# ViT tower on 8 cores: first expert products as three passes of rounded parts, with the weights split on GpSimd during attention

## The chip, the cores and the metric

One Trainium2 chip. The kernel is one program on all 8 cores; each core computes 4 of the 32 images, and the cores do not talk to each other. The time is device microseconds of the slowest core. The change is measured against the kernel before on the same chip.

## The reference, cut to what matters

```python
h = patches @ W_proj + b_proj                  # 64 patches of an image, 192 features
h = concat([cls_tok, h])                       # 65 tokens, all f32
h = h + attention(layernorm(h))                # 12 heads of 64, causal, softmax, W_O, b_O
x2 = layernorm(h)
w, idx = gate(x2)                              # sigmoid scores, 2 of 4 groups, 2 of 8 experts
h1 = einsum('td,eid->tei', x2, w1)             # "first products": 8 experts, 128 hidden
h3 = einsum('td,eid->tei', x2, w3)
y = einsum('tei,edi,te->td', silu(h1) * h3, w2, cw)
z = silu(x2 @ sw1.T) * (x2 @ sw3.T) @ sw2.T    # shared expert
out = h + y + z
```

The output must agree with this f32 computation.

## The kernel before

A core has 256 patch tokens in two tiles of 128 (t = 0, 1; two images each). The class token sees only itself under the causal mask and is the same for all images, so its row is computed once, beside the tiles: as column 128 (`CLS`) of the transposed x2, and by sums on GpSimd. Features are split into 128 (suffix `_a`) and 64 (suffix `_d`, held twice, in the upper and the lower rows, so that two products of 64 rows can run side by side on TensorE).

The order of work is written out by hand, engine by engine, with semaphores between the engines. Each engine takes its own instructions in that order, and a wait holds all that stands behind it.

- **Start.** SyncE issues the loads: pixels first (`pix0`, `pix1`), then `wqk`, `wv`, `wo`, `wffn` (three groups of three experts, group 0 holding the shared one), `w2`. TensorE embeds the patches; VectorE and GpSimd compute the deviation (`deviation` L724, the power on GpSimd in `inverse_deviation` L218), VectorE normalises, TensorE turns the tile, ScalarE copies it to `x_a` and `x_d` (`keep_x1` L609), VectorE makes the shifted tokens `xs_a`, `xs_d` (L741).
- **Attention.** Four units (tile, half of the heads): queries and keys, scores, softmax, turned probabilities, `attend(t)` (L434) into PSUM, copies of z by ScalarE and VectorE (`keep_z` L649, L771), `project(t)` (L450). The class token's value row goes through W_O as a sum of broadcasts on GpSimd, `osum` (L254 to L266), which `class_output` on TensorE (L461) adds to all rows. On VectorE, `class_output`, `class_deviation` and `class_normalise` (L885 to L887) stand ahead of `keep_h1(0)` and of the copy of z of tile 1; `class_normalise` waits for GpSimd's power of `c_mv`.
- **Experts.** `FFN` (L159) lists eight steps n: the shared expert with experts 1 and 2 for tile 0 and class (n = 0) and for tile 1 (n = 1), then experts 3 to 8, one for each step, with all 257 columns. `hidden_a(n)` and `hidden_d(n)` are the first products into two PSUM banks; ScalarE takes silu of one, VectorE multiplies (`product(n)` L832) into `hid`. From n = 4 on, `hidden_a(n)` waits for product n - 4 to free its banks. Between products 0 and 1 VectorE computes the routing (`route` L795), whose last result is `g_w`. `down(c, t)` (L508) multiplies by `w2`, and `add_down` (L840) adds with the weight from `g_w`.
- **Class token's experts.** GpSimd (L276 to L293) scales the class column of `hid` by its routing weights (`hidc`), multiplies `w2` by it and adds up the nine results, in two groups: experts 0 to 5 and then 6 to 8. TensorE's `class_down` (L520) sums this over the partitions, ahead of the last two down products.

Of the kernel before, what the change touches and what calls it, by code (L numbers as in the profile page):

```python
# [5 lines left out]
F32 = mybir.dt.float32  # L6
F32R = mybir.dt.float32r
# [5 lines left out]
P = 128  # L13
# [7 lines left out]
def vit_tower(nc, first, second, rows, rows_b, w_qk, w_v, w_o, w_ffn, w_2, out):  # L21
# [25 lines left out]
    with ExitStack() as ctx:  # L47
        def sb(name, shape, dt=F32):
            return ctx.enter_context(nc.sbuf_tensor(name, shape, dt))
# [7 lines left out]
        def bank(n):  # L57
# [18 lines left out]


# [20 lines left out]
        x2_a, x2_d = (sb(n, [P, TC]) for n in ("x2_a", "x2_d"))  # L98
        silu = sb("silu", [P, 3, HH * (P + 1)])
        hid = sb("hid", [P, NE, TC])  # L100
# [47 lines left out]
            "z_done", "z_act", "z_dve", "wo_done", "xn2_done", "x2_turned", "x2_act", "x2_dve", "cxb_done"))  # L148
        gate_done, gate_exp, gate_step = (sem(n) for n in ("gate_done", "gate_exp", "gate_step"))
# [10 lines left out]
            (c, 1, 0, TC, b) for c, b in ((3, 2), (4, 4), (5, 6), (6, 0), (7, 2), (8, 4))]  # L160
        NGS = 16


        def down_bank(c, t):
            return bank((6 + NT * c + t) % 8)
# [44 lines left out]
        def _(pool):  # L210
# [55 lines left out]
            nc.gpsimd.tensor_tensor(osum[0:1, 0], osum[0:1, 0], bo_row[:], ALU.add).then_inc(osum_done, 1)  # L266
            inverse_deviation(c_mv[:, 1, 1:2], c_step, 9)
# [5 lines left out]
            nc.gpsimd.tensor_copy(cxb[:, 1, :], x2_d[:, CLS:CLS + 1].to_broadcast([P, P])).then_inc(cxb_done, 1)  # L273


            pool.wait_ge(d_w2, 16)  # L276
            for c0, c1, prod in ((0, 6, 5), (6, NE, 8)):
                pool.wait_ge(f_prod, prod)
                pool.wait_ge(gate_step, NGS)
                r0 = max(c0, 1)  # L280
                if c0 == 0:
                    nc.gpsimd.tensor_copy(hidc[:, 0:1], hid[:, 0:1, CLS])  # L282
                step(nc.gpsimd.tensor_tensor(hidc[:, r0:c1], hid[:, r0:c1, CLS], g_w[:, 2, r0 - 1:c1 - 1], ALU.mult))
                step(nc.gpsimd.tensor_tensor(ysum[:, c0:c1], w2[:, c0:c1],  # L284
                                             hidc[:, c0:c1].unsqueeze(2).to_broadcast([P, c1 - c0, D]), ALU.mult))
                if c0 == 0:
# [3 lines left out]
                else:  # L290
                    step(nc.gpsimd.tensor_tensor(ysum[:, 6], ysum[:, 6], ysum[:, 7], ALU.add))
                    step(nc.gpsimd.tensor_tensor(ysum[:, 6], ysum[:, 6], ysum[:, 8], ALU.add))
                    nc.gpsimd.tensor_tensor(ysum[:, 0], ysum[:, 0], ysum[:, 6], ALU.add).then_inc(ysum_done, 1)  # L293

        @block.tensor
        def _(pe):
# [137 lines left out]
            def attend(t):  # L434
                b = (4, 6)[t]
# [12 lines left out]
                mm.then_inc(z_done, 1)  # L448

            def project(t):  # L450
                pe.wait_ge(z_act, t + 1)
                pe.wait_ge(z_dve, t + 1)
                if t == 0:
                    pe.wait_ge(d_o, 16)
                else:
                    pe.wait_ge(cout_kept, NT)
                for j in range(HP):
                    mm = pe.matmul(bank(2 + t)[:, 0:D], z[:, j, t, :], wo[:, j, :], start=(j == 0), stop=(j == HP - 1))  # L458
                mm.then_inc(wo_done, 1)
# [21 lines left out]
            def hidden_a(n):  # L481
                c0, count, x0, width, b = FFN[n]
                if n in (2, 3, 4, 5, 6, 7):

                    if n == 2:
                        pe.wait_ge(gate_exp, 1)
                    elif n >= 4:
                        pe.wait_ge(f_prod, n - 3)
                for i in range(count):
                    g, e = divmod(c0 + i, EG)  # L490
                    pe.wait_ge(d_ffn[g], 16)
                    for m in range(2):
# [115 lines left out]
        def _(act):  # L608
            def keep_x1(t):  # L609

                act.wait_ge(x1_turned, 2 * t + 1)
                nc.scalar.copy(x_a[:, t, :], bank((2, 0)[t])[:, 0:P]).then_inc(x1_act, 1)  # L612
                act.wait_ge(x1_dve, 2 * t + 1)
                nc.scalar.copy(x_d[:, t, :], bank((3, 1)[t])[0:DR, 0:P]).then_inc(x1_act, 1)
# [34 lines left out]
            def keep_z(t):  # L649
                act.wait_ge(z_done, t + 1)  # L650
                nc.scalar.copy(z[:, :, t, 0:NQ], bank((4, 6)[t])[:, 0:HF].rearrange("p (j c) -> p j c", c=NQ)  # L651
                               ).then_inc(z_act, 1)
# [13 lines left out]
            keep_h0(0)  # L666
            keep_h0(1)
            keep_x1(0)
            keep_qk(0)
            keep_x1(1)  # L670
# [22 lines left out]
            keep_z(1)  # L693
            act.wait_ge(x2_turned, 3)
            nc.scalar.copy(x2_a[:, 0:P + 1], bank(0)[:, 0:P + 1]).then_inc(x2_act, 1)  # L695
            act.wait_ge(x2_turned, 5)
            nc.scalar.copy(x2_a[:, P + 1:TC], bank(4)[:, 0:P]).then_inc(x2_act, 1)
            act.wait_ge(gate_done, 1)
# [7 lines left out]
        def _(dve):  # L706
# [64 lines left out]
            def keep_z(t):  # L771
                dve.wait_ge(z_done, t + 1)
                nc.vector.tensor_copy(z[:, :, t, NQ:P], bank((5, 7)[t])[:, 0:HF].rearrange("p (j c) -> p j c", c=NQ)
                                      ).then_inc(z_dve, 1)

# [89 lines left out]
            deviation(1, bank(1)[:, 0:D], mv1, stats1, ln1, 0)  # L865
            shifted_tokens(0)
# [21 lines left out]
            keep_h1(0, lambda: keep_z(1))  # L888
# [95 lines left out]
```

## Time and profile before

| | us |
|---|---|
| median of 3 runs | 66.73 (66.54 to 66.94) |
| the profiled execution | 66.5 |
| its span on the slowest core (core 6) | 64.7 |
| spans of the eight cores | 63.8 to 64.7 |
| TensorE busy | 59.3 (92% of the span) |
| VectorE busy | 34.9 (54%) |
| GpSimd busy | 22.6 (35%) |
| ScalarE busy | 21.1 (33%) |

All times of rows count from the start of the span. Matmuls are pipelined and their ends are modelled, so a busy TensorE is not one at its peak, and the distance from start to start is the better price of one. An f32 product shows as two records. The chain is followed back from the last instruction, at each step to what released it. Busy shares are averages over stages; what a stage waits for has to be read in the stage.

### The profile page before, as it was taken

The page shows a single profiled execution, that of the slowest core. Times are in us where ns is not written, and L with a number is a line of the kernel's source. Part 1 is how long each engine was busy: PE and PEld are TensorE (multiplying, and loading weights), DVE is VectorE, ACT ScalarE, POOL GpSimd, SP SyncE. Part 2 cuts the span into 40 slices and gives each one's busy share as a digit, 9 for nine tenths or more (in the row PEclk, how much of TensorE's full clock was granted, in tenths as well). Part 3 has the DMA queues.
Part 4 walks back from the last instruction along what each step waited for, and adds up shares of the span by engine and source line. Part 5 has one row for each costly group of instructions (what it writes and reads, how often), then busy time and mean ns, then how long its engine had stood idle before and what let it go on. Part 6 is the DMA issues. An engine that isn't in the chain of part 4 may idle for free.

```text
span 64.7 us, 1482 instructions; the slowest of 8 cores (63.8 to 64.7 us)
## 1 busy us (share of the span) xinstructions
PE 59.3 (92%) x573; PEld 47.1 (73%) x573; DVE 34.9 (54%) x110; ACT 21.1 (33%) x60; POOL 22.6 (35%) x52
## 2 busy tenths in 40 slices
PE   5999999699999999999999598999999999999830
PEld 1359779399879898564698496899867786999610
DVE  0440004952165569599675737310698901999860
ACT  0700001405695496747490201010860603300000
POOL 5582003240002999830003021500000089999400
PEclk9999999999999999999999999999999999999999
DMA  0799999999999960000000000000000000000003
GB/s 0 207 161 228 262 288 284 305 314 310 310 338 349 347 253 31 0 0 5 10 0 0 5 0 0 0 10 0 0 0 0 0 0 0 0 5 0 0 9 115
DMA packets 2187, 6.71 MB, mean 104 GB/s; under 512 B 250, under 2 KB 772, under 8 KB 2180
## 3 DMA queue, kind: packets, MB, share of 16 engines
q1 hardware_dynamic: 2168, 6.61, 34.0%
q8 instruction: 4, 0.07, 0.4%
q14 instruction: 3, 0.02, 0.1%
q10 hardware_dynamic: 12, 0.00, 0.0%
HBM read 6.42 MB, written 0.20 MB: 102 GB/s over the span
## 4 chain that ended last, share of the span: by engine, by line
PE 65%; POOL 13%; DVE 12%; issue 3%; ACT 2%; POOLq 1%; DVEq 0%
PE pair L299 8%; PE pair L458 6%; PE pair L352 5%; PE pair L335 5%; POOL ysum L284 5%; PE pair L494 5%; PE pair L363 4%; PE pair L343 4%; PE pair L305 4%; PE pair L318 4%; DVE hid L835 3%; PE pair L444 3%; PE pair L370 3%; POOL ysum L287 2%; PE pair L418 2%
## 5 line engine op out<-in xcount | busy, mean ns | idle before, releaser
L494 PE MATMUL pair<-x_a,wffn 128*128 128x257 f32 (+2 forms) x48 | 9.2, 338 | 0.4 <-ACT x_a L695 0.3
L494 PEld LDWEIGHTS pair<-x_a,wffn 128*128 128x128 f32 x48 | 7.1, 190 | 1.8 <-DVE hid L835 0.8
L517 PE MATMUL pair<-w,hid 128*128 128x192 f32 x36 | 6.3, 329 | 0.0
L220 POOL TENSOR_TENSOR mv<-mv,power 128x1 f32<-128x1 f32 x4 | 2.2, 550 | 11.7 <-DVE mv L731 11.7
L517 PEld LDWEIGHTS pair<-w,hid 128*128 128x128 f32 x36 | 5.8, 190 | 0.3 <-issue 0.3
L299 PE MATMUL pair<-const-bfloat16-1.0 128*128 128x512 bf16 x13 | 5.0, 551 | 0.8 <-PEq L973 0.8
L504 PE MATMUL pair<-x_d,wffn 64*128 64x257 f32 (+2 forms) x48 | 5.4, 344 | 0.0
L849 DVE SCALAR_TENSOR_TENSOR y_out<-pair,g_w,y_out 128x192 f32<-128x192 f32 x16 | 5.4, 410 | 0.0
L305 PE MATMUL pair<-pix 128*128 128x192 f32 x24 | 5.2, 363 | 0.0
L625 ACT ACTIVATE q<-pair,wqk 128x128 f32<-128x128 f32 x12 | 3.5, 364 | 4.9 <-PE pair L354 4.9
L835 DVE TENSOR_TENSOR hid<-pair,silu 128x257 f32<-128x257 f32 (+2 forms) x8 | 3.5, 454 | 3.1 <-ACT silu L659 3.0
L305 PEld LDWEIGHTS pair<-pix 128*128 128x128 f32 x24 | 4.5, 211 | 0.8 <-DMA pix<-first 0.5
L458 PE MATMUL pair<-wo,z 128*128 128x192 f32 x24 | 4.3, 329 | 0.7 <-ACT z L651 0.7
L659 ACT ACTIVATE silu<-pair 128x257 f32<-128x257 f32 (+2 forms) x8 | 3.1, 405 | 5.3 <-PE pair L504 5.1
L504 PEld LDWEIGHTS pair<-x_d,wffn 64*128 64x128 f32 x48 | 4.0, 186 | 0.9 <-issue 0.7
L458 PEld LDWEIGHTS pair<-wo,z 128*128 128x128 f32 x24 | 3.8, 190 | 0.8 <-ACT z L651 0.8
L335 PE MATMUL pair<-x_a,wqk 128*128 128x128 f32 x24 | 3.6, 287 | 0.6 <-ACT x_a L612 0.6
L282 POOL COPY hidc<-hid 128x1 f32<-128x1 f32 x1 | 0.2, 188 | 10.5 <-DVE hid L835 10.5
L335 PEld LDWEIGHTS pair<-x_a,wqk 128*128 128x128 f32 x24 | 3.0, 191 | 1.1 <-DMA wqk<-w_qk 0.8
L352 PE MATMUL pair<-x_d,wqk 64*128 64x128 f32 x24 | 3.7, 289 | 0.0
L354 PE MATMUL pair<-xs_d,wqk 64*128 64x128 f32 x24 | 3.7, 289 | 0.0
L299 PEld LDWEIGHTS pair<-const-bfloat16-1.0 128*128 128x128 bf16 x13 | 1.5, 126 | 3.0 <-issue 2.7
(140 smaller groups left out, 110.5 us busy)
## 6 DMA issues: line engine op xcount, KB each, us to landing
wffn<-w_ffn SPq DMA_DIRECT2D x3, 576.0 KB, 10.8
wqk<-w_qk SPq DMA_DIRECT2D x2, 588.0 KB, 8.3
pix<-first SPq DMA_DIRECT2D x3, 320.0 KB, 5.5
w<-w SPq DMA_DIRECT2D x1, 864.0 KB, 13.4
wv<-w_v SPq DMA_DIRECT2D x1, 576.0 KB, 8.2
wo<-w_o SPq DMA_DIRECT2D x1, 576.0 KB, 9.0
pix<-second SPq DMA_DIRECT2D x2, 192.0 KB, 7.4
out<-y_out SPq DMA_DIRECT2D x2, 96.0 KB
```

The costliest lines, as they stand in the source:

```text
L299: pe.matmul(dst[:, 0:columns], warm, nc.const_aps.tensor(1.0, [P, columns], BF16), start=True, stop=True)
L305: mm = pe.matmul(bank(t)[:, 0:D], x, pix0[:, c, 0:D], start=(t == 0 and c == 0), stop=(c == KC - 1))
L335: pe.matmul(bank(b)[:, j * P:(j + 1) * P], wqk[:, half, j * P:(j + 1) * P], x_a[:, t, :], start=(j == 0), stop=False, skip_group_check=True)
L352: pe.matmul(bank(b)[:, j * P:(j + 1) * P], wqk[0:DR, half, c], x_d[:, t, :], start=False, stop=True, skip_group_check=True)
L354: mm = pe.matmul(bank(b + 1)[:, j * P:(j + 1) * P], wqk[DR:P, half, c], xs_d[DR:P, t, :], start=False, stop=True, skip_group_check=True)
L458: mm = pe.matmul(bank(2 + t)[:, 0:D], z[:, j, t, :], wo[:, j, :], start=(j == 0), stop=(j == HP - 1))
L494: pe.matmul(bank(b + m)[:, i * width:(i + 1) * width], wffn[:, g, w:w + P], x2_a[:, x0:x0 + width], start=(i == 0), stop=False, skip_group ...
L504: mm = pe.matmul(bank(b + m)[:, i * width:(i + 1) * width], wffn[rows, g, w:w + P], x2_d[rows, x0:x0 + width], start=False, stop=True, ski ...
L517: mm = pe.matmul(down_bank(c, t)[:, 0:D], hid[:, c, tile_columns(t)], w2[:, c, :], start=True, stop=True)
L625: ins = nc.scalar.activation(q[:, jj, t * P:(t + 1) * P], bank(4 + 2 * (n % 2))[:, j * P:(j + 1) * P], ACT.Identity, bias=bq[:, jj:jj + 1])
L835: nc.vector.tensor_tensor(hid[:, c0:c0 + count, x0:x0 + width], bank(b + 1)[:, 0:count * width].rearrange("p (e c) -> p e c", c=width), si ...
L849: ins = nc.vector.scalar_tensor_tensor(out=y_out[:, t, :], in0=src, scalar=g_w[:, t, c - 1:c], in1=y_out[:, t, :], op0=ALU.mult, op1=ALU.add)
```

## The change

- **Rounded parts.** The weights of experts 3 to 8 are split into `w_hi` (the weight in the type f32r) and `w_lo` (weight minus `w_hi`, as f32r), x2 into `xa_hi`, `xa_lo`, `xd_hi`, `xd_lo`. Each first product of these experts is now three matmuls of 258 columns of the f32r type (hi*hi, hi*lo, lo*hi) that add up in the same bank, in place of one f32 matmul of 257 columns. The lo*lo part is left out of the sum. Tiles are one column wider for that.
- **Who splits.** GpSimd splits the weights in six pieces of 384 columns right behind `osum`, ahead of the class token's power. ScalarE casts x2 to its hi parts behind the copies of `x2_a`, and GpSimd makes the lo parts.
- **Orders.** ScalarE copies `x_a` and `x_d` of tile 0 ahead of `h0` of tile 1; VectorE puts `shifted_tokens(0)` between the statistics and the deviation of tile 1. z of tile 1 is given over in two halves, in banks 6 and 4. Experts 3 and 4 swap banks (so do 7 and 8), and the wait for `gate_exp` moves from step 2 to step 3; the down products take the banks in the order in which they come free.
- **Class sum.** Three groups of three experts instead of six and three; the first needs only product 0 and `g_w`.

```diff
+        w_hi, w_lo = (sb(n, [P, 2, 3 * EG * P], F32R) for n in ("w_hi", "w_lo"))
+        xa_hi, xa_lo, xd_hi, xd_lo = (sb(n, [P, TC + 1], F32R) for n in ("xa_hi", "xa_lo", "xd_hi", "xd_lo"))
...
-            (c, 1, 0, TC, b) for c, b in ((3, 2), (4, 4), (5, 6), (6, 0), (7, 2), (8, 4))]
+            (c, 1, 0, TC + 1, b) for c, b in ((3, 4), (4, 2), (5, 6), (6, 0), (7, 4), (8, 2))]
+        Z_PARTS = [(0, slice(0, HP), 4), (1, slice(0, HH), 6), (1, slice(HH, HP), 4)]
...
-            return bank((6 + NT * c + t) % 8)
+            return bank((6, 7, 0, 1, 4, 5, 2, 3)[(NT * c + t) % 8])
...
             nc.gpsimd.tensor_tensor(osum[0:1, 0], osum[0:1, 0], bo_row[:], ALU.add).then_inc(osum_done, 1)
+            nc.gpsimd.memset(x2_a[:, TC:TC + 1], 0.0)
+            nc.gpsimd.memset(x2_d[:, TC:TC + 1], 0.0).then_inc(x2_pad, 1)
+            for g in range(2):
+                pool.wait_ge(d_ffn[g + 1], 16)
+                for m in range(3):
+                    c = slice(m * EG * P, (m + 1) * EG * P)
+                    step(nc.gpsimd.tensor_copy(w_hi[:, g, c], wffn[:, g + 1, c]))
+                    ins = nc.gpsimd.tensor_tensor(w_lo[:, g, c], wffn[:, g + 1, c], w_hi[:, g, c].bitcast(F32),
+                                                  ALU.subtract)
+                ins.then_inc(w_split, 1)
             inverse_deviation(c_mv[:, 1, 1:2], c_step, 9)
             inverse_deviation(mv2[:, 0, 1:2], ln2[0], 4)
...
+            pool.wait_ge(x2_hi, 1)
+            nc.gpsimd.tensor_tensor(xa_lo[:], x2_a[:], xa_hi[:].bitcast(F32), ALU.subtract).then_inc(x2_lo, 1)
+            pool.wait_ge(x2_hi, 2)
+            nc.gpsimd.tensor_tensor(xd_lo[:], x2_d[:], xd_hi[:].bitcast(F32), ALU.subtract).then_inc(x2_lo, 1)
...
-            for c0, c1, prod in ((0, 6, 5), (6, NE, 8)):
+            for c0, prod in ((0, 1), (3, 5), (6, 8)):
+                c1 = c0 + 3
                 pool.wait_ge(f_prod, prod)
-                pool.wait_ge(gate_step, NGS)
...
+                    b = 4 if t == 0 else 6 - 2 * half
                     pe.wait_ge(pt_kept, 2 * t + half + 1)
+                    if t == 1 and half == 1:
+                        mm.then_inc(z_done, 1)
...
-                    if n == 2:
+                    if n == 3:
                         pe.wait_ge(gate_exp, 1)
...
+                    pe.wait_ge(w_split, g)
+                    pe.wait_ge(x2_lo, 1)
+                    for m in range(2):
+                        w = slice((2 * e + m) * P, (2 * e + m + 1) * P)
+                        dst = bank(b + m)[:, 0:width]
+                        pe.matmul(dst, w_hi[:, g - 1, w], xa_hi[:], start=True, stop=False, skip_group_check=True)
+                        pe.matmul(dst, w_hi[:, g - 1, w], xa_lo[:], start=False, stop=False, skip_group_check=True)
+                        pe.matmul(dst, w_lo[:, g - 1, w], xa_hi[:], start=False, stop=False, skip_group_check=True)
...
+                    pe.wait_ge(x2_lo, 2)
+                    for wt, xt in ((w_hi, xd_hi), (w_hi, xd_lo), (w_lo, xd_hi)):
+                        for m in range(2):
+                            rows = slice(m * DR, (m + 1) * DR)
+                            mm = pe.matmul(bank(b + m)[:, 0:width], wt[rows, g - 1, w], xt[rows, :], start=False,
+                                           stop=(wt is w_lo), skip_group_check=True)
...
             keep_h0(0)
+            keep_x1_a(0)
+            keep_x1_d(0)
             keep_h0(1)
-            keep_x1(0)
...
+            nc.scalar.copy(xa_hi[:], x2_a[:]).then_inc(x2_hi, 1)
+            act.wait_ge(x2_dve, 2)
+            nc.scalar.copy(xd_hi[:], x2_d[:]).then_inc(x2_hi, 1)
...
-            deviation(1, bank(1)[:, 0:D], mv1, stats1, ln1, 0)
-            shifted_tokens(0)
+            deviation(1, bank(1)[:, 0:D], mv1, stats1, ln1, 0, lambda: shifted_tokens(0))
...
-            keep_h1(0, lambda: keep_z(1))
+            keep_h1(0, keep_z_of_tile_1)
```

GpSimd between the class value sum (`osum`) and the experts, before; `c_mv` is the class tokens' deviation, `mv` that of a tile:

```order
L265 TENSOR_TENSOR osum<-osum 128x192
L266 TENSOR_TENSOR osum<-osum,bo_row 1x192
L220 TENSOR_TENSOR c_mv<-c_mv,power 4x1
L220 TENSOR_TENSOR mv<-mv,power 128x1 x2
L271 COPY cxb<-x_a 128x128
```

The same place after the change (five more pairs of cast and subtraction stand where the dots are):

```order
L272 TENSOR_TENSOR osum<-osum,bo_row 1x192
L274 MEMSET x_a 128x1
L275 MEMSET x_d 128x1
L280 CAST w_hi<-wffn 128x384
L281 TENSOR_TENSOR w_lo<-wffn,w_hi 128x384
...
L226 TENSOR_TENSOR c_mv<-c_mv,power 4x1
L226 TENSOR_TENSOR mv<-mv,power 128x1 x2
L288 COPY cxb<-x_a 128x128
```

Twelve instructions of 384 columns and two of one column now stand ahead of the class power.

VectorE behind that power, before (`c_xn` are the class tokens normalised, h<-pair,h is h1 of a tile):

```order
L715 TENSOR_SCALAR c_mv<-c_mv 4x1
L720 TENSOR_SCALAR c_xn<-c_h,c_mv 4x192
L721 TENSOR_SCALAR c_xn<-c_h,c_mv 4x64
L786 TENSOR_TENSOR h<-pair,h 128x192
L725 BN_STATS stats<-h 128x6
L773 COPY z<-pair 128x6x64
L729 BN_AGGR mv<-stats 128x2
```

And after:

```order
L777 TENSOR_SCALAR c_mv<-c_mv 4x1
L782 TENSOR_SCALAR c_xn<-c_h,c_mv 4x192
L783 TENSOR_SCALAR c_xn<-c_h,c_mv 4x64
L854 TENSOR_TENSOR h<-pair,h 128x192
L787 BN_STATS stats<-h 128x6
L836 COPY z<-pair 128x3x64 x2
L791 BN_AGGR mv<-stats 128x2
```

Only the copy of z of tile 1 changes, into two halves; all of it still stands behind the class normalisation.

GpSimd at the end of the kernel, before (`ysum` is the class sum, `w` is `w2`):

```order
L282 COPY hidc<-hid 128x1
L283 TENSOR_TENSOR hidc<-hid,g_w 128x5
L284 TENSOR_TENSOR ysum<-w,hidc 128x1152
L287 TENSOR_TENSOR ysum<-ysum 128x576
L288 TENSOR_TENSOR ysum<-ysum 128x192
L289 TENSOR_TENSOR ysum<-ysum 128x192
L283 TENSOR_TENSOR hidc<-hid,g_w 128x3
L284 TENSOR_TENSOR ysum<-w,hidc 128x576
```

And after:

```order
L302 COPY hidc<-hid 128x1
L305 TENSOR_TENSOR hidc<-hid,g_w 128x2
L306 TENSOR_TENSOR ysum<-w,hidc 128x576
L305 TENSOR_TENSOR hidc<-hid,g_w 128x3
L306 TENSOR_TENSOR ysum<-w,hidc 128x576
L309 TENSOR_TENSOR ysum<-ysum 128x576
L310 TENSOR_TENSOR ysum<-ysum 128x192
L311 TENSOR_TENSOR ysum<-ysum 128x192
```

The product over six experts is cut into two of three, and the first of these needs only experts 0 to 2.

## Rows read from the trace of the kernel before

**Rows 1.** The page: its head, its row of granted clock, its chain by engine.

```profile
span 64.7 us, 1482 instructions; the slowest of 8 cores (63.8 to 64.7 us)
...
PEclk9999999999999999999999999999999999999999
...
PE 65%; POOL 13%; DVE 12%; issue 3%; ACT 2%; POOLq 1%; DVEq 0%
```

**Rows 2.** The end of the chain: start us, us, engine, tile, line.

```profile
50.52 0.10 DVE g_w L829
...
52.29 2.12 POOL ysum L284
...
54.48 1.42 POOL ysum L287
...
60.79 0.59 PE pair L523 x2
```

**Rows 3.** Timeline: start us, us, engine, line, operation, count; experts 3 to 8.

```profile
50.00 0.53 DVE L835 TENSOR_TENSOR hid<-pair,silu 128x384 f32<-128x384 f32 x1
...
50.79 2.87 PE L494 MATMUL pair<-x_a,wffn 128*128 128x257 f32 x12
...
53.59 1.57 PE L504 MATMUL pair<-x_d,wffn 64*128 64x257 f32 x12
...
55.09 5.47 PE L517 MATMUL pair<-w,hid 128*128 128x192 f32 x32
...
56.49 4.63 DVE L849 SCALAR_TENSOR_TENSOR y_out<-pair,g_w,y_out 128x192 f32<-128x192 f32 x14
```

**Rows 4.** Timeline of the end of attention, with what ended an idle time.

```profile
27.54 0.58 POOL L266 TENSOR_TENSOR osum<-osum,bo_row 1x192 f32<-1x192 f32 x1
...
34.26 0.54 POOL L220 TENSOR_TENSOR c_mv<-c_mv,power 4x1 f32<-4x1 f32 x1 [6.15 <-DVE c_mv L715]
...
35.16 0.93 PE L444 MATMUL pair<-pt,v 64*64 64x64 f32 x48
35.35 0.34 DVE L786 TENSOR_TENSOR h<-pair,h 128x192 f32<-128x192 f32 x1
...
36.16 0.56 DVE L773 COPY z<-pair 128x384 f32<-128x384 f32 x1
...
36.82 2.19 PE L458 MATMUL pair<-wo,z 128*128 128x192 f32 x12 [0.73 <-ACT z L651]
```

**Rows 5.** Groups by form, GpSimd: forms, count, busy us, mean ns.

```profile
L287 POOL TENSOR_TENSOR ysum<-ysum 128x576 f32<-128x576 f32 x1 | 1.4, 1404 | 0.1
...
L284 POOL TENSOR_TENSOR ysum<-w,hidc 128x576 f32<-128x576 f32 x1 | 1.1, 1150 | 0.1
...
L264 POOL TENSOR_TENSOR osum<-osum 128x192 f32<-128x192 f32 x1 | 0.6, 589 | 0.1
...
L238 POOL CAST mask_b<-mask 128x195 bf16<-128x195 f32 x1 | 0.4, 351 | 0.1
...
L271 POOL COPY cxb<-x_a 128x128 f32<-128x128 f32 x1 | 0.3, 294 | 0.0
```

**Rows 6.** Timeline where VectorE's and GpSimd's two-input instructions meet.

```profile
21.02 0.80 DVE L767 TENSOR_TENSOR pn<-s,rsum 128x384 f32<-128x384 f32 x1
...
24.12 2.00 POOL L261 TENSOR_TENSOR osum<-osum 128x192 f32<-128x192 f32 x3
...
25.10 0.57 DVE L767 TENSOR_TENSOR pn<-s,rsum 128x384 f32<-128x384 f32 x1
```

**Rows 7.** Timeline of the first queries, ScalarE and TensorE's weight load.

```profile
12.31 0.27 ACT L612 COPY x_a<-pair 128x128 f32<-128x128 f32 x1
...
12.69 0.74 PEld L335 LDWEIGHTS pair<-x_a,wqk 128*128 128x128 f32 x6 [0.79 <-DMA wqk<-w_qk]
```

**Rows 8.** The chain in order of time, its first pieces.

```profile
0.78 4.00 PE pair L299 x9
4.78 1.28 PE pair L305 x4
```

More of the change, by code:

```diff
@@ L97, in vit_tower @@
         z = sb("z", [P, HP, NT, P])
-        x2_a, x2_d = (sb(n, [P, TC]) for n in ("x2_a", "x2_d"))
+        x2_a, x2_d = (sb(n, [P, TC + 1]) for n in ("x2_a", "x2_d"))
         silu = sb("silu", [P, 3, HH * (P + 1)])
-        hid = sb("hid", [P, NE, TC])
+        hid = sb("hid", [P, NE, TC + 1])
         stats1, stats2 = (sb(n, [P, NT, 6]) for n in ("stats1", "stats2"))
@@ L148, in vit_tower @@
             "z_done", "z_act", "z_dve", "wo_done", "xn2_done", "x2_turned", "x2_act", "x2_dve", "cxb_done"))
+        w_split, x2_hi, x2_lo, x2_pad = (sem(n) for n in ("w_split", "x2_hi", "x2_lo", "x2_pad"))
         gate_done, gate_exp, gate_step = (sem(n) for n in ("gate_done", "gate_exp", "gate_step"))
@@ L273, in _ @@
             nc.gpsimd.tensor_copy(cxb[:, 1, :], x2_d[:, CLS:CLS + 1].to_broadcast([P, P])).then_inc(cxb_done, 1)
+            pool.wait_ge(x2_hi, 1)
+            nc.gpsimd.tensor_tensor(xa_lo[:], x2_a[:], xa_hi[:].bitcast(F32), ALU.subtract).then_inc(x2_lo, 1)
+            pool.wait_ge(x2_hi, 2)
+            nc.gpsimd.tensor_tensor(xd_lo[:], x2_d[:], xd_hi[:].bitcast(F32), ALU.subtract).then_inc(x2_lo, 1)
             pool.wait_ge(d_w2, 16)
[L277 removed]
+            for c0, prod in ((0, 1), (3, 5), (6, 8)):
+                c1 = c0 + 3
                 pool.wait_ge(f_prod, prod)
[L279 to L280 removed]
                 if c0 == 0:
                     nc.gpsimd.tensor_copy(hidc[:, 0:1], hid[:, 0:1, CLS])
+                    pool.wait_ge(gate_step, NGS)
+                r0 = max(c0, 1)
                 step(nc.gpsimd.tensor_tensor(hidc[:, r0:c1], hid[:, r0:c1, CLS], g_w[:, 2, r0 - 1:c1 - 1], ALU.mult))
                 step(nc.gpsimd.tensor_tensor(ysum[:, c0:c1], w2[:, c0:c1],
[L285 to L286 removed]
+                                             hidc[:, c0:c1].unsqueeze(2).to_broadcast([P, 3, D]), ALU.mult))
+                if c0 == 3:
                     step(nc.gpsimd.tensor_tensor(ysum[:, 0:3], ysum[:, 0:3], ysum[:, 3:6], ALU.add))
@@ L289, in _ @@
                     step(nc.gpsimd.tensor_tensor(ysum[:, 0], ysum[:, 0], ysum[:, 2], ALU.add))
-                else:
+                elif c0 == 6:
                     step(nc.gpsimd.tensor_tensor(ysum[:, 6], ysum[:, 6], ysum[:, 7], ALU.add))
@@ L457, in project @@
                 for j in range(HP):
+                    if t == 1 and j == HH:
+                        pe.wait_ge(z_act, 3)
+                        pe.wait_ge(z_dve, 3)
                     mm = pe.matmul(bank(2 + t)[:, 0:D], z[:, j, t, :], wo[:, j, :], start=(j == 0), stop=(j == HP - 1))
@@ L488, in hidden_a @@
                         pe.wait_ge(f_prod, n - 3)
+                if n >= 2:
+                    g, e = divmod(c0, EG)
+                    pe.wait_ge(w_split, g)
[6 more added lines that the diff above has]
+                        pe.matmul(dst, w_lo[:, g - 1, w], xa_hi[:], start=False, stop=False, skip_group_check=True)
+                    return
                 for i in range(count):
@@ L498, in hidden_d @@
                 c0, count, x0, width, b = FFN[n]
+                if n >= 2:
+                    g, e = divmod(c0, EG)
+                    w = slice((2 * EG + e) * P, (2 * EG + e + 1) * P)
+                    pe.wait_ge(x2_lo, 2)
[4 more added lines that the diff above has]
+                                           stop=(wt is w_lo), skip_group_check=True)
+                    mm.then_inc(f_done, 1)
+                    return
                 for i in range(count):
@@ L608, in _, with keep_x1_a, keep_x1_d @@
         def _(act):
-            def keep_x1(t):
+            def keep_x1_a(t):
                 act.wait_ge(x1_turned, 2 * t + 1)
                 nc.scalar.copy(x_a[:, t, :], bank((2, 0)[t])[:, 0:P]).then_inc(x1_act, 1)
+            def keep_x1_d(t):
                 act.wait_ge(x1_dve, 2 * t + 1)
@@ L647, in keep_p, with keep_z @@
                 nc.scalar.copy(pt[:, u].rearrange("p j c -> p (j c)"), bank(u % 2)[:, 0:HF]).then_inc(pt_kept, 1)
-            def keep_z(t):
-                act.wait_ge(z_done, t + 1)
-                nc.scalar.copy(z[:, :, t, 0:NQ], bank((4, 6)[t])[:, 0:HF].rearrange("p (j c) -> p j c", c=NQ)
+            def keep_z(n):
+                act.wait_ge(z_done, n + 1)
+                t, j, b = Z_PARTS[n]
+                nc.scalar.copy(z[:, j, t, 0:NQ],
+                               bank(b)[:, j.start * NQ:j.stop * NQ].rearrange("p (j c) -> p j c", c=NQ)
                                ).then_inc(z_act, 1)
@@ L666, in _ @@
             keep_h0(0)
+            keep_x1_a(0)
+            keep_x1_d(0)
             keep_h0(1)
-            keep_x1(0)
             keep_qk(0)
-            keep_x1(1)
+            keep_x1_a(1)
+            keep_x1_d(1)
             keep_qk(1)
@@ L693, in _ @@
             keep_z(1)
+            keep_z(2)
             act.wait_ge(x2_turned, 3)
@@ L697, in _ @@
             nc.scalar.copy(x2_a[:, P + 1:TC], bank(4)[:, 0:P]).then_inc(x2_act, 1)
+            act.wait_ge(x2_act, 2)
+            act.wait_ge(x2_pad, 1)
+            nc.scalar.copy(xa_hi[:], x2_a[:]).then_inc(x2_hi, 1)
+            act.wait_ge(x2_dve, 2)
+            nc.scalar.copy(xd_hi[:], x2_d[:]).then_inc(x2_hi, 1)
             act.wait_ge(gate_done, 1)
@@ L769, in probabilities, with keep_z, keep_z_of_tile_1 @@
                                         ).then_inc(p_done, 1)
-            def keep_z(t):
-                dve.wait_ge(z_done, t + 1)
-                nc.vector.tensor_copy(z[:, :, t, NQ:P], bank((5, 7)[t])[:, 0:HF].rearrange("p (j c) -> p j c", c=NQ)
+            def keep_z(n):
+                dve.wait_ge(z_done, n + 1)
+                t, j, b = Z_PARTS[n]
+                nc.vector.tensor_copy(z[:, j, t, NQ:P],
+                                      bank(b + 1)[:, j.start * NQ:j.stop * NQ].rearrange("p (j c) -> p j c", c=NQ)
                                       ).then_inc(z_dve, 1)
+            def keep_z_of_tile_1():
+                keep_z(1)
+                keep_z(2)
             def class_output():
```

1 line of the change is left out of this document (removed).

## The prediction

> **What bounds the kernel now.** I read the page first, then the chain that ended last, then the order of time around the two places that the change touches. The profiled core is the slowest, with a span of 64.7 us; its execution took 66.5 us, so 1.8 us lie outside the span, and 66.5 is 0.23 us under the median of 66.73. The chain is 65% TensorE, and the rest is mostly GpSimd and VectorE [rows 1]. Three stretches matter.
>
> First, the end. The chain leaves TensorE when the routing weights are ready (g_w, 50.62), passes through the last hidden products and enters GpSimd, where the class tokens' second product is summed: ysum from 52.29 on, until TensorE can take it up at 60.79 [rows 2]. The rest of the block runs beside this and is only just as early: TensorE starts the down products at 55.09 (0.34 us for each of 16), VectorE adds them at 0.33 us each from about 56 on, and ends at 61.1 [rows 3]. So the end is set by two paths within half a microsecond, and a faster TensorE alone brings almost nothing.
>
> Second, the middle of attention. GpSimd finishes the class tokens' value sum at 28.12 and then has nothing until 34.26, when it takes one tiny power (0.54 us) for the class tokens' deviation. VectorE waits for that power, and behind that wait are queued the two class normalisations, h1 of tile 0 (35.35), its statistics, and the copy of z of tile 1 (36.16). TensorE's projection of tile 1 starts at 36.82, as soon as z is there [rows 4]. GpSimd looks idle here, but its queue feeds VectorE's, and VectorE's feeds TensorE's. This is the point to see: the idle share of GpSimd says nothing of how late its next small instruction may come.
>
> Third, the start: TensorE's first query product waits for x_a, which ScalarE copies after the copy of h0 of tile 1; the weight load behind it is put down to the DMA of wqk [rows 7].
>
> **Splitting the weights on GpSimd (added, on the path).** Twelve instructions of 128x384 are put between osum and the class power. The order of the code shows that nothing can pass them: an engine takes its queue in order. No row has this size or type, so I work the prices out from rows [rows 5]. The subtraction reads two whole inputs, like the osum and ysum additions: 0.59 us at 192 columns, 1.40 us at 576, so by the line between them 1.00 us at 384. Bounds: two thirds of the ysum product of 576 columns (1.15), 0.77 us; twice 0.59, 1.19 us. The cast is nearest to the mask's cast, 0.35 us at 195 columns, and the cxb copy, 0.29 at 128; their difference gives 0.85 ns a column, so 0.51 us. Bounds: 0.35, as if columns were free, and 0.69, all of it by column. Each subtraction also waits for its cast: 0.07 us between dependent GpSimd instructions [rows 2]. A pair is 1.58 us (1.19 to 1.95), six are 9.5 us (7.1 to 11.7).
>
> Both engines can hold each other up: a VectorE product of probabilities that met GpSimd's products for osum took 0.80 us, the next one 0.57, and that one met three GpSimd additions, which took 2.00 us together instead of the 1.8 of three at 0.59 [rows 5, 6]. Two such VectorE products (at 29.4 and 30.7) will meet the split: I add 0.3 us on GpSimd. Their delay on VectorE itself, up to 1 us, is hidden by more than a microsecond of slack before the projection's z.
>
> Sum: osum ends at 28.12, two one-column memsets 0.1, six pairs 9.5, meeting 0.3: GpSimd is free at 38.0 instead of standing ready at 34.26. The class power is **3.75 us late** (1.1 to 6.3). From there the old distances hold: power to start of z copy 1.9 us, and z is now copied in two halves, of which the first lets TensorE start (0.35 us, by the 0.34 of h1's 192 columns from PSUM, instead of 0.56) [rows 4]. The projection of tile 1 starts at 38.0 + 1.9 + 0.35 + 0.1 = 40.35 instead of 36.82, so the shift is **+3.5 us** (0.9 to 6.1). The second half copy is covered by the projection's first three products. What was hidden by cover before: TensorE's attend(1) (35.16 to 36.1) needs nothing of this and stays, so the whole shift is TensorE idle, about 4.2 us in one piece. All after it (turning x2, the shared expert, the gate) moves by the same amount, as each waits for the one before it; GpSimd has long been done by the time the power of tile 0 is due, so it is charged once.
>
> **Order at the start (moved).** ScalarE copies x_a before h0 of tile 1, and VectorE shifts the tokens before it finishes the deviation of tile 1. x_a can then be copied about 0.5 us earlier, but the weight load may be held by the landing of wqk [rows 7], so the gain lies between 0 and 0.5. The deviation of tile 1 comes about 0.6 us later on VectorE, which TensorE's first queries and keys (2.4 us) cover. I take **-0.3 us**.
>
> **Rounded parts (replaced).** Six f32 products of 257 columns now take 2.80 us (50.79 to 53.59), 0.47 each: four sweeps of 0.117, which is one column a cycle at 2.4 GHz. The paired 64-row ones take 1.50 us for three experts, 12 pair sweeps of 0.125 [rows 3]. As three sweeps a product the stage of three experts costs 2.1 + 1.1 = 3.2 us instead of 4.3. No row shows the rounded type; bounds are one sweep a pass, and the f32 price for each pass (a rival below). In the first three experts this brings nothing: experts 6 to 8 need the banks freed by the products of VectorE, and the one for expert 6 needs product(1), which ends at 50.53 behind the routing [rows 3]. In the second three it counts: down starts at 50.58 + 3.2 = 53.8 instead of 55.09, and VectorE's adds end near 59.8 instead of 61.1.
>
> The casts of x2 (two on ScalarE, two subtractions on GpSimd of about 0.7 us) lie in the 3 us in which both wait for the gate; covered. If that cover were gone they would cost 2.2 us. The new bank numbers only let expert 3 start without the gate's exp, which was no wait before.
>
> **Class sum in three groups.** The first three experts' product now runs as soon as g_w is there: 50.7 to 52.1. Then ysum of three experts (1.15 us instead of the 2.11 of six) starts at 52.45 instead of 52.29, and the addition behind it at 53.67 instead of 54.48 [rows 2]. The class product comes at 59.98 instead of 60.79. VectorE's adds are done by 59.8, so this is the later one: **-0.8 us** (0 if the sweeps bring nothing, since then the adds hold the end).
>
> **Sum:** +3.5 - 0.3 - 0.8 = +2.4 us, 66.5 + 2.4 = 68.9 in a profiled execution, 69.1 as a median.
>
> **Rival 1, the clock falls in the gap.** TensorE would sit idle for 4.2 us, longer than anything in this trace after its start. What a cold start does is in the rows: nine 512-column products took 4.00 us, 0.44 each or one column a cycle at 1.2 GHz, and four f32 records of 192 columns then took 0.32 us each, though the page's row of the granted clock prints its highest digit there too [rows 1, 8]; the projection's twelve such records take 2.19 us, 0.18 each [rows 4]. If the idle gap puts the engine back to the lower level, the projection alone costs 12 x 0.14 = 1.7 us more. At the start the low level lasted from 0.78 to past 6.06, 5.3 us, of which half would be lost: 2.6 us. I take 2.0: 71.1 us. Against it: no row of this trace shows a fall, and the gap could be shorter. The metric is the slowest of eight cores, and it is enough that one of them falls.
> The Trainium skill, "TensorE: Matmul & The Clock Gate", in "Why this matters for your kernels", asks for no long idle gaps between matmul bursts, since the array then returns to the lower clock. By that rule the sum would be 71.1, without it 69.1; no row of before has such a gap to judge it by.
>
> **Rival 2, the split fits.** It decides at the class power: if a pair took 1.01 us, six would end at 34.26 and nothing would shift; the time would be 66.73 - 0.3 - 0.8 = 65.6. For it: GpSimd has 6 us free. Against: even the lowest prices give 1.19 us a pair, which is +0.9 - 1.1, about no change. A faster result than that needs a price below all rows.
>
> **Rival 3, a rounded pass is more than one sweep.** With two sweeps a pass the experts' first products cost 1.5 times as much, 12.9 instead of 8.6 us, and all of it is on the path: 69.1 + 4.3 + 0.8 = 74 us; with four, over 85.
>
> **Numbers.** GpSimd late with the clock held: 0.50, 69.1 us, 67.3 to 70.9 (its full bounds, 66.5 to 71.6, need every price at one end). Late and the clock fallen: 0.38, about 71.1, from 69.5 to 73. Split fits or nearly: 0.07, 65.6 to 66.9. Sweeps: 0.05. The range 67.3 to 72.3 leaves out the last two and the upper end of the second. A measurement of this kernel can tell about 0.5% (0.33 us) from no change: faster 0.03, within 0.5% 0.04, slower 0.93.
>
> **What would show it.** Right: cast and subtraction pairs on GpSimd of about 1.6 us up to about 38; the class power right behind them; VectorE idle before its class normalisation by about 4 us; TensorE idle by about 4 us before the projection of tile 1; down products starting some 1.3 us sooner after g_w; class sum ending 9.3 instead of 10.1 us after g_w. The clock rival shows as f32 records of 192 columns at over 0.3 us in the projection. Wrong: GpSimd instructions of 384 columns well under 0.5 us, or a first product of three passes that is not shorter than the f32 one.

## The result, and the profile after

| | us |
|---|---|
| the changed kernel, median of 4 runs | 73.97 (71.89 to 75.98) |
| the kernel before, beside it, median of 4 | 66.64 (66.54 to 66.94) |
| ratio | 1.084, interval 1.072 to 1.096 |
| predicted | 69.1, range 67.3 to 72.3 |

The change makes the kernel slower, as predicted, but by 7.3 us and not by 2.4: the median lies 1.7 us above the range. The ratio compares only the two faster executions, 71.89 and 72.67 us (mean 72.28, 5.6 us above the kernel before and at the upper end of the range), while the median holds all four. The profiled execution took 71.89 us, the fastest of the four, so what its trace shows is the mild form. The page of its slowest core (5), its row of granted clock and its chain by engine, and the view of all cores:

```profile
span 70.1 us, 1556 instructions; the slowest of 8 cores (67.6 to 70.1 us)
...
PEclk9999999999999999999998555557999999999999
...
PE 53%; DMA 12%; POOL 11%; issue 8%; DVE 7%; SPq 3%; ACT 1%; POOLq 1%; DVEq 0%
```

```profile
core 0: 68.8 us, clock 0.975
core 1: 68.5 us, clock 0.966
core 2: 68.9 us, clock 0.946
core 3: 70.0 us, clock 0.951
core 4: 69.8 us, clock 0.951
core 5: 70.1 us, clock 0.927
core 6: 67.6 us, clock 0.975
core 7: 68.0 us, clock 0.969
```

In [rows 1] the clock's row has only nines; here five slices show 5. Every core has such a hole. Since there are two levels and the lower is half, 2 x (1 - mean) x span is the time at 1.2 GHz behind the start of the kernel, where the row shows its highest digit in both kernels: 3.4 us on cores 0 and 6, 10.2 us on core 5. In the other three executions the slowest core had 17.8, 17.6 and 10.2 us of it.

The end of attention on core 5, to be held against [rows 4] (timeline: start us, us, engine, line, operation, what ended an idle time):

```profile
26.33 0.58 POOL L272 TENSOR_TENSOR osum<-osum,bo_row 1x192 f32<-1x192 f32 x1
...
33.96 0.93 PE L469 MATMUL pair<-pt,v 64*64 64x64 f32 x48
...
35.80 0.99 POOL L281 TENSOR_TENSOR w_lo<-wffn,w_hi 128x384 fp32r<-128x384 f32 x1
36.75 0.54 POOL L226 TENSOR_TENSOR c_mv<-c_mv,power 4x1 f32<-4x1 f32 x1
37.32 0.37 DVE L782 TENSOR_SCALAR c_xn<-c_h,c_mv 4x192 f32<-4x192 f32 x1 [4.34 <-POOL c_mv L226]
...
38.49 0.60 DVE L836 COPY z<-pair 128x192 f32<-128x192 f32 x2
38.93 4.18 PE L486 MATMUL pair<-wo,z 128*128 128x192 f32 x12 [4.04 <-issue]
```

Read it from the top. GpSimd ends osum at 26.91 and comes to the class power at 36.75, 9.84 us later; before it was 6.14 (28.12 to 34.26). So the power is 3.70 us late. VectorE stands for 4.34 us before it, TensorE for 4.04 before the projection of tile 1 (3.96 to 4.08 on the eight cores). Then comes what the sum had not: the projection's twelve records take 4.18 us instead of 2.19, 0.35 each, the lower clock. By stretch, on the same core:

```profile
core 5: us, PE busy (x) PEld busy (x) DVE busy (x) ACT busy (x) POOL busy (x), PEclk, DMA share, GB/s
38.00:44.00 6.00, 4.91 (x16) 4.43 (x16) 2.69 (x11) 0.23 (x1) 0.55 (x1) 0.50 0.00 1
44.00:50.00 6.00, 5.91 (x39) 5.46 (x39) 1.37 (x6) 1.02 (x4) 2.27 (x5) 0.66 0.01 4
50.00:56.00 6.00, 5.65 (x56) 5.07 (x56) 3.66 (x15) 2.47 (x6) 0.63 (x2) 1.00 0.00 0
```

TensorE works through the stretch from 44 to 50 almost without a gap (5.91 of 6.00) and is still at 0.66. The instructions of the split, grouped by form, and the end of the kernel in the timeline:

```profile
L281 POOL TENSOR_TENSOR w_lo<-wffn,w_hi 128x384 fp32r<-128x384 f32 x6 | 6.0, 998 | 0.5
L280 POOL CAST w_hi<-wffn 128x384 fp32r<-128x384 f32 x6 | 3.7, 609 | 0.0
```

```profile
53.61 0.28 PE L525 MATMUL pair<-xa_lo,w_hi 128*128 128x258 f32 x1
...
53.73 0.28 PE L526 MATMUL pair<-xa_hi,w_lo 128*128 128x258 f32 x1
...
60.37 5.47 PE L567 MATMUL pair<-w,hid 128*128 128x192 f32 x32
...
66.15 0.59 PE L573 MATMUL pair<-ysum,ones 128*128 128x192 f32 x2 [0.32 <-POOL ysum L315]
```

The subtraction costs the 1.00 us that the line between two rows gave, the cast 0.5, and 0.83 twice where it met a VectorE product. Rounded passes of 258 columns start 0.12 us apart: one sweep each. The end is still closed by GpSimd's class sum.

### The profile page after: what moved, and what is told of

It reads as the page before. It is cut to its first block, busy times and chain, and to the rows that moved or that the text cites. A ratio compares the mean times of both kernels' runs of the same rounds, so it can differ in the third digit from the quotient of the medians.

```text
span 70.1 us, 1556 instructions; the slowest of 8 cores (67.6 to 70.1 us)
## 1 busy us (share of the span) xinstructions
PE 61.0 (87%) x597; PEld 50.0 (71%) x597; DVE 35.3 (50%) x111; ACT 22.0 (31%) x63; POOL 34.1 (49%) x70
## 4 chain that ended last, share of the span: by engine, by line
PE 53%; DMA 12%; POOL 11%; issue 8%; DVE 7%; SPq 3%; ACT 1%; POOLq 1%; DVEq 0%
DMA wqk<-w_qk 12%; PE pair L486 9%; PE pair L533 6%; POOL ysum L306 5%; PE pair L357 5%; PE pair L374 5%; PE pair L385 4%; PE pair L340 4%; PE pair L365 4%; PE pair L469 3%; PE pair L392 2%; POOL ysum L309 2%; PE pair L440 2%; SPq L191 2%; PE pair L554 1%
## 5 line engine op out<-in xcount | busy, mean ns | idle before, releaser
L486 PE MATMUL pair<-wo,z 128*128 128x192 f32 x24 | 6.3, 432 | 4.0 <-issue 4.0
L486 PEld LDWEIGHTS pair<-wo,z 128*128 128x128 f32 x24 | 5.6, 261 | 4.2 <-issue 4.2
L281 POOL TENSOR_TENSOR w_lo<-wffn,w_hi 128x384 fp32r<-128x384 f32 x6 | 6.0, 998 | 0.5
L533 PE MATMUL pair<-x_a,wffn 128*128 128x129 f32 (+1 forms) x24 | 4.5, 359 | 0.2 <-ACT x_a L752 0.2
L903 DVE TENSOR_TENSOR hid<-pair,silu 128x258 f32<-128x258 f32 (+2 forms) x8 | 3.3, 453 | 2.3 <-ACT silu L713 2.3
L713 ACT ACTIVATE silu<-pair 128x258 f32<-128x258 f32 (+2 forms) x8 | 3.1, 407 | 4.5 <-PE pair L545 4.5
L533 PEld LDWEIGHTS pair<-x_a,wffn 128*128 128x128 f32 x24 | 4.1, 262 | 0.3 <-ACT x_a L752 0.3
L524 PE MATMUL pair<-xa_hi,w_hi 128*128 128x258 f32 x12 | 3.7, 310 | 0.4 <-DVE hid L903 0.3
L280 POOL CAST w_hi<-wffn 128x384 fp32r<-128x384 f32 x6 | 3.7, 609 | 0.0
L683 ACT ACTIVATE k<-pair,wqk 128x128 f32<-128x128 f32 x12 | 3.6, 387 | 0.0
```

The source lines that it names most:

```text
L280: step(nc.gpsimd.tensor_copy(w_hi[:, g, c], wffn[:, g + 1, c]))
L281: ins = nc.gpsimd.tensor_tensor(w_lo[:, g, c], wffn[:, g + 1, c], w_hi[:, g, c].bitcast(F32), ALU.subtract)
L524: pe.matmul(dst, w_hi[:, g - 1, w], xa_hi[:], start=True, stop=False, skip_group_check=True)
```

## The experiments

No kernel here leaves out work of the reference; three add products or parts that nobody reads. Each is compared with runs of the kernel before on the same chip: median 66.68 us for the first four kernels, 66.55 for the last four.

**The split alone.** To the kernel before, only the split is added; its products stay f32.

```diff
 osum ... .then_inc(osum_done, 1)
+            for g in range(2):
+                pool.wait_ge(d_ffn[g + 1], 16)
+                for m in range(3):
...
+                    step(nc.gpsimd.tensor_copy(w_hi[:, g, c], wffn[:, g + 1, c]))
+                    ins = nc.gpsimd.tensor_tensor(w_lo[:, g, c], wffn[:, g + 1, c], w_hi[:, g, c].bitcast(F32),
+                                                  ALU.subtract)
```

> The kernel before with one part alone: the twelve GpSimd instructions that split the weights stand behind osum, and nothing reads what they make; products stay f32, orders as before. Theory (the queue of GpSimd and then the clock): the class power starts about 9.8 us behind the end of osum instead of 6.1, the projection of tile 1 starts 3.5 us later, TensorE idles some 4 us, and its granted clock falls to half on most cores; 66.6 + 3.5 = 70.1 us for the queue, and with the clock 72 to 76, spread from run to run. Rival (the loss and the low clock come from the passes of rounded parts or from the new orders): the clock stays at 1.00 and the time lies between 66.6 and 70.1.

Measured: 76.12 us (73.31 to 76.91). Core 1, the slowest of the profiled execution, clock 0.886:

```profile
PEclk9999999999999999999995555555559999999999
```

```profile
40.18 4.18 PE L468 MATMUL pair<-wo,z 128*128 128x192 f32 x12 [4.18 <-issue]
```

All 32 cores were at 0.976 or less. So these twelve instructions alone bring the whole loss, with no rounded product in the kernel. The rest of the change takes something back: on the cores whose clock was about 0.975, the median span is 69.5 us here (18 cores) and 68.0 in the changed kernel (9 cores).

**The changed kernel with TensorE kept busy in the gap.** Sixteen bf16 products of 512 columns on constants, into a bank that is free then.

```diff
             attend(1)
+            keep_warm(16, bank(0))
             project(1)
```

> The changed kernel with 16 bf16 matmuls of 512 columns (about 3.4 us) between attend(1) and the projection of tile 1, where TensorE sat idle 4.0 us; nothing reads them. Theory: the idle stretch is what lets the clock fall; now it stays at 1.00 on all cores and the time is that of the late queue alone, 69.1 us (68.5 to 69.7), with a small spread. Rival (the clock falls for another reason, as what the passes of rounded parts draw): granted clocks of 0.93 to 0.97 as before and 72 to 74 us.

Measured: 68.85 us (68.62 to 69.6), ratio 1.037 (1.030 to 1.044), every core at 0.99 or more.

```profile
35.50 3.67 PE L321 MATMUL pair<-const-bfloat16-1.0 128*128 128x512 bf16 x16
37.42 0.54 POOL L226 TENSOR_TENSOR c_mv<-c_mv,power 4x1 f32<-4x1 f32 x1
...
39.60 2.19 PE L486 MATMUL pair<-wo,z 128*128 128x192 f32 x12 [0.43 <-issue]
```

The same late power, the same late projection, and it takes 2.19 us again. This run parts the loss in two: 68.85 - 66.68 = 2.2 us is the late queue net of the gains, and 73.97 - 68.85 = 5.1 us is the clock (3.4 us if only the two faster executions of the changed kernel are counted, 72.28 - 68.85).

**The split interleaved.** Three pairs stay behind osum; the others go into gaps that GpSimd has between the powers.

```diff
+            for m in range(3):
+                split(0, m)
             inverse_deviation(c_mv[:, 1, 1:2], c_step, 9)
+            pool.wait_ge(c_step, 11)
+            split(1, 0)
             inverse_deviation(mv2[:, 0, 1:2], ln2[0], 4)
+            pool.wait_ge(xn2_done, 2)
+            split(1, 1)
             inverse_deviation(mv2[:, 1, 1:2], ln2[1], 4)
...
+            split(1, 2)
```

> The changed kernel with the same twelve instructions in other places of GpSimd's queue: three pairs behind osum, then the class power; one pair behind it once the class tokens are normalised, then the power of tile 0; one pair once that tile is normalised, then the power of tile 1; the last pair behind the cxb copies. Theory (only the place in the queue was wrong): no small power waits, clock 1.00, and what remains is -0.3 from the start and -0.8 from the class sum: 65.5 us (65.0 to 66.1). Rival (GpSimd and VectorE hold each other up wherever they meet, or the passes of rounded parts cost more than they save): 66.6 or more.

Measured: 65.31 us (64.91 to 65.76), ratio 0.981 (0.976 to 0.985). It beats both kernels; all the work of the split is still there, and all 48 cores of its six executions were at 0.99 or more.

```profile
34.22 0.54 POOL L226 TENSOR_TENSOR c_mv<-c_mv,power 4x1 f32<-4x1 f32 x1 [1.31 <-DVE c_mv L785]
...
35.45 0.50 POOL L279 CAST w_hi<-wffn 128x384 fp32r<-128x384 f32 x1 [0.69 <-DVE c_xn L791]
...
36.40 2.19 PE L494 MATMUL pair<-wo,z 128*128 128x192 f32 x12 [0.35 <-ACT z L712]
36.98 0.56 POOL L226 TENSOR_TENSOR mv<-mv,power 128x1 f32<-128x1 f32 x1
```

GpSimd waits 1.31 us for VectorE before the class power, not VectorE for GpSimd: there is room, and the fourth pair (35.45 to 37.03) ends in time for tile 0's power.

**The orders alone.** The changed kernel without the split and the casts, with f32 first products; the orders, the bank numbers and the three groups of the class sum stay.

```diff
-            (c, 1, 0, TC + 1, b) for c, b in ((3, 4), (4, 2), (5, 6), (6, 0), (7, 4), (8, 2))]
+            (c, 1, 0, TC, b) for c, b in ((3, 4), (4, 2), (5, 6), (6, 0), (7, 4), (8, 2))]
...
-                    step(nc.gpsimd.tensor_copy(w_hi[:, g, c], wffn[:, g + 1, c]))
...
-                        pe.matmul(dst, w_hi[:, g - 1, w], xa_lo[:], start=False, stop=False, skip_group_check=True)
```

> The changed kernel without the split and without rounded parts: experts 3 to 8 have f32 products of 257 columns as before, but all orders, the banks, z in two halves and the class sum in three groups are those of the change. Theory (the adds on VectorE hold the end as soon as the class sum comes earlier, and only faster first products move them): -0.3 from the start and -0.2 from the class sum, 66.1 us (65.8 to 66.4), so rounded parts are worth 0.6 where their split is hidden. Rival (the class sum alone holds the end): 65.5, the same as with interleaved splits, and rounded parts are worth nothing.

Measured: 65.54 us (65.37 to 65.9), ratio 0.985 (0.981 to 0.989): 0.6 us better than I had expected, and only 0.2 us behind the interleaved kernel. Two views of it, the projection of tile 1 and the end of its chain:

```profile
35.49 0.67 ACT L667 COPY z<-pair 128x192 f32<-128x192 f32 x2 [1.96 <-PE pair L454]
...
36.13 2.19 PE L471 MATMUL pair<-wo,z 128*128 128x192 f32 x12 [0.35 <-ACT z L667]
```

```profile
55.37 0.32 DVE y_out L872 x2
60.62 0.40 DVE y_out L875
61.02 0.33 DVEq L47
```

TensorE waits 0.35 us for z where it waited 0.73 [rows 4]: handing z over in halves gains 0.38 us when the queue is on time. The chain now ends in VectorE's adds, as expected. The rounded parts, for which all the splitting is done, are worth 65.54 - 65.31 = 0.2 us, and the two ranges overlap.

**The start alone.** The kernel before with the new order on ScalarE and VectorE at the start.

```diff
+            keep_x1_a(0)
+            keep_x1_d(0)
             keep_h0(1)
-            keep_x1(0)
...
-            deviation(1, bank(1)[:, 0:D], mv1, stats1, ln1, 0)
-            shifted_tokens(0)
+            deviation(1, bank(1)[:, 0:D], mv1, stats1, ln1, 0, lambda: shifted_tokens(0))
```

> The kernel before with the orders of the start alone: ScalarE copies x_a and x_d of tile 0 ahead of h0 of tile 1, VectorE shifts the tokens of tile 0 ahead of the deviation of tile 1. Theory (the first query product waits for x_a, seldom for wqk): -0.3 us, 66.35 (66.1 to 66.6). Rival (the landing of wqk holds it on the slowest core): no change, 66.65.

Measured: 66.27 us (12 runs) against 66.55 (17 runs), ratio 0.996 (0.994 to 0.999): -0.28 us. The first query product on the slowest core (7) of the profiled execution:

```profile
12.72 0.94 PE L335 MATMUL pair<-x_a,wqk 128*128 128x128 f32 x6 [0.84 <-DMA wqk<-w_qk]
```

On four of the eight cores this product still waits for `x_a`, but for 0.18 to 0.19 us instead of 0.55 to 0.85. On the other four, the slowest among them, it waits for the landing of `wqk`, and there the earlier copy brings nothing at this point.

**The class sum in two groups again**, in the interleaved kernel.

```diff
-            for c0, prod in ((0, 1), (3, 5), (6, 8)):
-                c1 = c0 + 3
+            for c0, c1, prod in ((0, 6, 5), (6, NE, 8)):
```

> The kernel of interleaved splits with the class sum in two groups again, experts 0 to 5 and 6 to 8. Theory (the class sum holds the end, so its 0.8 us are given back in full, and the passes of rounded parts save TensorE and VectorE 1.3 us that nobody sees): 66.1 us (65.8 to 66.4). Rival (the end follows TensorE and the adds): 65.3 as with three groups.

Measured: 65.87 us (65.84 to 66.01), ratio 0.990 (0.987 to 0.993), against 0.981 with three groups. The chains end in the same way, half a microsecond apart (three groups first, then two):

```profile
59.59 0.59 PE pair L581 x2
60.18 0.66 PE pair L575 x4
60.88 0.41 DVE y_out L925
```

```profile
60.12 0.59 PE pair L580 x2
60.72 0.66 PE pair L574 x4
61.41 0.41 DVE y_out L924
```

The medians are 0.56 us apart; the two kernels ran on different chips, and by the ratios, each against the kernel before beside it, the difference is 0.6. In the traces, counted from the start of g_w, the class product comes 10.35 us behind it with two groups (49.77 to 60.12) and 9.57 with three (50.02 to 59.59): 0.78 us, the size that the prediction had taken.

**A shorter cover.** As the second run, with 5 products instead of 16, so that some 2.9 us of idle time are left.

```diff
             attend(1)
+            keep_warm(5, bank(0))
             project(1)
```

> The changed kernel with only 5 bf16 matmuls of 512 columns (1.1 us) behind attend(1), so that TensorE idles about 3.0 us in one piece instead of 4.0. If the clock falls only for the last microsecond of the gap: 1.00 on all cores and 68.9 us as with sixteen. If a gap of 3 us is as good as one of 4: clocks of 0.93 to 0.97 and 72 to 75 us. Between them (some cores, some runs): 69 to 73, widely spread. I lean to the first.

Measured: 75.49 us (70.69 to 75.76). I had leaned to a held clock; the median is no lower than that of the changed kernel, though one execution is (70.69). The cores differ, though. The projection of tile 1 on core 1 (clock 0.993) and on core 3 (0.881) of the same execution:

```profile
39.36 2.19 PE L486 MATMUL pair<-wo,z 128*128 128x192 f32 x12 [2.87 <-issue]
```

```profile
39.70 4.18 PE L486 MATMUL pair<-wo,z 128*128 128x192 f32 x12 [2.86 <-issue]
```

The same gap to 0.01 us, and one fell. Over five executions 17 of 40 cores stayed at 0.99 or more; with no cover none of 32 did, with the full cover all 32. The slowest core decides the time, so a clock that holds on two cores in five is worth nothing.

**The class normalisation moved out of the way.** VectorE does it behind the normalisation of tile 0, so that nothing that feeds the projection waits for the class power.

```diff
-            class_normalise(c_h1[:], c_xn2, 1, 6)
...
             normalise(0, h1[:, 0, :], xn2, mv2, ln2, 5, xn2_done)
+            class_normalise(c_h1[:], c_xn2, 1, 6)
```

> The changed kernel with the split in the same place of GpSimd's queue, but on VectorE the class tokens' normalisation stands behind h1, the z copies and the normalisation of tile 0. Theory (the loss comes through VectorE's queue behind the wait for the class power): z of tile 1 is copied on time, the projection starts near 36.5 instead of 39 to 40, and what is left is that the power of tile 0 comes at about 38.6 instead of 37.1 and the class columns are turned 1.3 us later; TensorE idles under 2 us, clock 1.00, 66.64 + 1.3 - 0.3 - 0.8 = 66.85 us (66.4 to 67.4). Rival (GpSimd's split holds the others up by meeting them, wherever they stand): 68.5 or more.

Measured: 71.11 us (71.33, 71.03, 71.18, 68.07). On core 1 of the profiled execution, whose clock was 0.898:

```profile
36.10 2.19 PE L486 MATMUL pair<-wo,z 128*128 128x192 f32 x12 [0.29 <-ACT z L704]
39.17 0.58 PE L340 MATMUL pair<-ident,xn 128*128 128x128 f32 x2 [0.89 <-DVE xn L798]
39.93 0.28 PE L626 MATMUL pair<-ident,c_xn 4*128 4x4 f32 x2 [0.17 <-DVE c_xn L783]
40.50 1.86 PE L533 MATMUL pair<-x_a,wffn 128*128 128x129 f32 x12 [0.30 <-ACT x_a L752]
```

```profile
38.00:44.00 6.00, 4.65 (x28) 3.64 (x26) 3.16 (x12) 0.87 (x4) 1.82 (x5) 0.81 0.01 3
44.00:50.00 6.00, 6.00 (x35) 5.55 (x36) 0.00 (x0) 0.55 (x3) 1.42 (x2) 0.50 0.01 1
50.00:56.00 6.00, 6.00 (x39) 5.55 (x38) 4.37 (x18) 2.25 (x5) 1.30 (x3) 0.55 0.00 0
```

The queue part came out: the projection is on time, and the six cores whose clock held have spans of 63.5 to 64.7 us. With the 1.8 us outside the span the slowest of them would make 66.5, the time of the kernel before. But the clock fell on two of the eight cores here, and on 11 of 32 over the four executions, although TensorE's longest wait on core 1 is 0.89 us. Three short gaps stand close together there, 0.89, 0.17 and 0.30 us in the 2.2 us between the end of the projection and the first expert product; in the kernel before and in the interleaved one only the last of them is there. The granted clock of core 1 is 0.93 from 40 to 42 us and 0.50 from 42 to 44. Core 2 of the same execution has the same three gaps, and its clock held (0.997):

```profile
38.63 0.58 PE L340 MATMUL pair<-ident,xn 128*128 128x128 f32 x2 [0.93 <-DVE xn L798]
```

So this version does not show what I wanted it to show, and it says that a gap of four microseconds is not the only thing that brings the clock down. Whether the three short gaps together did it is not shown.

## Why the prediction was wrong

**The step that failed** is the choice between the likeliest case and rival 1, with that rival's price. The prediction gave the fallen clock 0.38 and 2.0 us, from 1.7 to 2.6. In the four executions all 32 cores fell, and with the gap filled none did, so the fall was the case to forecast. The price was too low because it was read from the start of the kernel, 5.3 us at the lower clock. The row of clock shows that the low stretch outlasts the projection by far: 10.2 to 17.8 us on the slowest cores, through the first experts' products. Each microsecond of it costs about 0.4: from the first query to the end of the span, core 5 took 58.6 us with 10.2 us of it, the kept-warm kernel 54.5 with 0.9. The difference of the medians, 5.1 us, is the price; by the two faster executions alone it is 3.4, still above the 2.6 of the rival's upper end. That the slowest of eight cores counts was said in the rival and not used in its price; the sum of the two, 71.1, would have been 2.9 us short too.

By the Trainium skill, "TensorE: Matmul & The Clock Gate", section "Why this matters for your kernels", long idle gaps between bursts of matmuls bring the array back to its lower clock. The changed kernel agrees, with a gap of 4.0 us and 32 of 32 cores fallen. The last two runs go beyond it: with 2.87 us of idle time the clock held on one core, with 2.86 it fell on another, and on a third it fell with no gap above 0.89 us.

**The late power: right.** Predicted 9.9 us from osum to the class power and 3.75 us late, measured 9.84 and 3.70. Pair, 1.58 us predicted; 1.52 where nothing was met (cast 0.50, subtraction 1.00), and the meetings added 0.66 in two casts instead of 0.3. VectorE's product was held up there too, 1.13 us for the 0.57 of [rows 6]; it stayed hidden, as said.

**The gap on TensorE: right.** 4.2 us predicted, 4.04 measured. And with the clock held the whole sum is right: +2.4 us predicted, +2.2 measured (68.85 against 66.68, where the prediction had 69.1 against 66.73).

**The start: right in size**, -0.3 predicted, -0.28 measured (0.1 to 0.4 by the interval). The path is the predicted one on half the cores only; on the slowest core of that run's trace the landing of `wqk` holds the product, which the prediction had named as the limit of the gain. Which later step carries the gain there is open.

**The rounded parts: right in size, wrong in what they are worth.** Passes are one sweep, 0.12 us. Counted from g_w, down starts sooner, by the interleaved kernel 3.8 us behind g_w (50.02 to 53.80) instead of 4.6. But GpSimd's class sum then holds the end, and the gain shows as 0.2 us. The prediction had made the class sum's 0.8 us hang on the sweeps ("0 if the sweeps bring nothing, since then the adds hold the end"). That is a second step that missed. [rows 3] shows only 14 of the 16 adds; the last two stand behind the class product. They ended 12.04 us behind the start of g_w in the kernel before (50.44 to 62.48) and 11.58 behind it with the new orders alone (49.76 to 61.34), so an earlier class sum moves the end without any faster product. Without any rounded part the orders give 66.68 - 65.54 = 1.14 us, of which the start is 0.28 and the halves of z 0.38. The halves were counted in the sum only as part of the shift. Some 0.5 us are left for the three groups, in line with the 0.46 of the adds. With the rounded parts beside them they give more, 0.56 by the medians and 0.78 by the traces.

**Rival 2 and rival 3: out.** A pair costs 1.5 us, not 1.01, and no pass is longer than a sweep.

**What stays open.** Why the low stretch lasts 3.4 us on one core and 17.8 on another in the same program, and what brought the clock down in the last experiment. Whether a few products in the 0.89 us gap would have held it there was not tried. The clock can also fall without any of these changes: one of the eleven executions of the kernel before beside the first four experiments took 74.92 us (the median of 66.68 counts it), with a mean clock of 0.83 on two cores and 0.95 on two others, and no trace of it was kept.

## What to carry to other kernels

An engine with much idle time can still be one whose next tiny instruction is due: work put on it belongs behind that instruction, or cut up into the real gaps, which turned 74.0 us into 65.3 with the same work. When a change opens a gap of some microseconds on TensorE, forecast the lower clock on the slowest of all cores, and price it by the whole stage behind the gap, not by the instruction after it. And before rounded parts are bought with extra work, try the rest of the change without them: here they were worth 0.2 us of 1.4.

## What I had not expected of the hardware

- The clock can stay low under full load: 0.50 and 0.55 in two stretches in which TensorE was busy for 6.00 of 6.00 us.
- Cores with the same program and the same gap (2.87 and 2.86 us) differ in whether the clock falls, and the time at the lower clock goes from 3.4 to 17.8 us.
- A GpSimd cast of 384 columns that meets a VectorE product takes 0.83 instead of 0.50 us, and that product 1.13 instead of 0.57.
